# A graph layer's message gather: 40 rows a turn on SyncE in place of 32, 22 rows a pair on ScalarE in place of 20

**Profile.** How to read it: one execution, slowest core, us unless ns; L and a number is a source line. 1 busy time by engine, 2 the same in 40 slices (tenths; PEclk the granted TensorE clock), 3 DMA queues, 4 the chain that set the end, 5 groups by cost and what they waited for, 6 DMA issues and landing times.

```text
span 2852.2 us, 50293 instructions
## 1 busy us (share of the span) xinstructions
PE 1636.2 (57%) x12878; PEld 1314.4 (46%) x12879; DVE 1040.5 (36%) x3151; ACT 791.1 (28%) x923; POOL 1519.3 (53%) x1611
## 2 busy tenths in 40 slices
PE   1426556656556556555555566566565655555567
PEld 1425444444445444444444454454444444444456
DVE  2634333333323333333333333333333333333336
ACT  0534222222222222222222222222222222222234
POOL 7153556556555565565565565555555655655640
PEclk6757676767676777776767776676767777767779
DMA  4441222222222221222222222222222222222220
GB/s 146 135 158 42 55 58 69 52 62 70 57 61 60 65 69 51 65 68 58 58 69 58 62 62 59 68 59 58 69 61 60 64 57 65 64 57 65 64 63 26
DMA packets 122524, 190.41 MB, mean 67 GB/s; under 512 B 36900, under 2 KB 70408, under 8 KB 122108
## 3 DMA queue, kind: packets, MB, share of 16 engines
q0 software_dynamic: 51392, 105.35, 14.4%
q1 hardware_dynamic: 63164, 79.86, 9.4%
q10 hardware_dynamic: 7680, 1.98, 0.3%
HBM read 174.25 MB, written 12.80 MB: 66 GB/s over the span
## 4 chain that ended last, share of the span: by engine, by line
ACTq 41%; issue 25%; ACT 17%; another core or an unknown queue 12%; DVE 2%; PE 2%; DVEq 0%
ACTq L582 38%; ACT TB L599 8%; ACT TB L593 4%; ACT TB L596 3%; ACTq L571 2%; ACT XG L488 1%; PE PW L873 1%; DVE XG L777 1%; ACT TF L609 1%; DVE SCR L635 0%; DVE TB L656 0%; PE PA L892 0%; ACTq L592 0%; DVEq L739 0%
## 5 line engine op out<-in xcount | busy, mean ns | idle before, releaser
L466 POOL DMA_INDIRECT XG<-xp_scratch,IX x1542 | 1458.3, 946 | 1230.4 <-PE PA L892 601.8
L735 DVE SCALAR_TENSOR_TENSOR TB<-PX,TB 128x1024 f32<-128x1024 f32 x208 | 254.4, 1223 | 1315.7 <-issue 857.2
L873 PEld LDWEIGHTS PW<-W,TB 128*128 128x128 f32 x3314 | 668.1, 281 | 31.5
L593 ACT ACTIVATE TB<-PX 128x1024 f32<-128x1024 f32 x208 | 212.7, 1022 | 1661.5 <-remote 852.0
L873 PE MATMUL PW<-W,TB 128*128 128x128 f32 x3314 | 660.6, 365 | 0.0
L892 PE MATMUL PA<-OH,XG 128*64 128x64 f32 x6408 | 385.9, 255 | 341.2 <-issue 339.6
L870 PE MATMUL PW<-BPB,ones 128*128 128x512 bf16 x415 | 221.4, 533 | 562.9 <-issue 434.4
L892 PEld LDWEIGHTS PA<-OH,XG 128*64 128x64 f32 x6408 | 310.4, 164 | 413.0 <-issue 394.1
L777 DVE SCALAR_TENSOR_TENSOR XG<-PW,CC,XG 128x128 f32<-128x128 f32 x1602 | 450.9, 341 | 43.3 <-remote 43.3
L870 PEld LDWEIGHTS PW<-BPB,ones 128*128 128x128 bf16 x415 | 43.3, 104 | 696.5 <-issue 693.1
L857 PE MATMUL PX<-AT,W 51*128 51x256 f32 x1662 | 318.1, 515 | 2.6 <-ACT XG L488 2.6
(11 more groups left out here) (103 smaller groups left out, 610.3 us busy)
## 6 DMA issues: line engine op xcount, KB each, us to landing
HA<-xp_scratch ACTq DMA_DIRECT2D x3840, 0.5 KB
HT<-xp_scratch SPq DMA_DIRECT2D x3092, 0.5 KB
AT<-attr_t SPq DMA_DIRECT2D x206, 200.0 KB
XG<-xp_scratch,IX POOLq DMA_INDIRECT x1542, 4.0
AG<-zero SPq DMA_DIRECT2D x1, 6400.0 KB
xp_scratch<-XG SPq DMA_DIRECT2D x24, 256.0 KB, 2.4
XR<-x SPq DMA_DIRECT2D x24, 256.0 KB
out<-XR SPq DMA_DIRECT2D x24, 256.0 KB
```

Source lines behind the costliest of these rows:

```text
L466: e.indirect_dma_start(XG[q % XG_N][0:p, k * D:(k + 1) * D], None, xp, bass.IndirectOffsetOnAxis(ap=IX[0:p, t0 + k:t0 + k + 1], axis=0)).t ...
L593: e.activation(T, PXP[pair % 2][:, :], ACT.Abs).then_inc(s_ab, 1)
L735: e.scalar_tensor_tensor(out=T, in0=PXP[pair % 2][:, :], scalar=0.0, in1=T, op0=ALU.max, op1=ALU.add).then_inc(s_h, 1)
L873: ins = e.matmul(P[0:p, k * D:(k + 1) * D], TB[q % TB_N][:, k * TILE:k * TILE + p], W2[:, :], start=False, stop=(k == n - 1), skip_group_c ...
```

**Starting point.**

| | before |
|---|---|
| median of 3 runs | 2852.83 us (2852.63 to 2858.5) |
| the profiled execution | 2854.03 us, span 2852.2 us |
| PE, DVE, ACT, POOL busy | 1636.2, 1040.5, 791.1, 1519.3 us |
| granted TensorE clock, mean | 0.718 |
| GpSimd gathers from `xp_scratch` | 1542, mean 946 ns, 0.3 us between two |
| single-row DMAs of ScalarE (`HA`) | 3840 |
| single-row DMAs of SyncE (`HT`) | 3092 |
| waits of ScalarE's Abs for "remote" | 852.0 us in 84 waits |
| waits of GpSimd's gathers for the sums on TensorE | 601.8 us in 133 waits |
| waits of SyncE's attribute loads in the loop | 36.5 us for "remote", 26.9 us for TensorE |

**Task.**

```python
h = relu(layernorm(x))                                  # x: 12500 x 128
C = 0.5 * (cos(edge_weight * PI / 10) + 1)              # 212500 edges
W = (ssp(edge_attr @ mlp_w1 + mlp_b1) @ mlp_w2 + mlp_b2) * C[:, None]   # edge_attr: 212500 x 50
xp = h @ lin1_w
agg = segment_sum(xp[src] * W, dst, num_segments=12500) # dst is sorted
out = ssp(agg @ lin2_w + lin2_b) @ lin_w + lin_b        # ssp(x) = softplus(x) - log 2
return x + out
```

**Modification.**

`ROWS` goes from 32 to 40 and SyncE's turn loads its addresses in two groups of 20 from a table laid out by turns. `PAIR_ROWS` goes from 20 to 22, with four rows behind Abs, four behind Exp and 14 behind Ln. The number of tiles fetched by SyncE goes from 25 (the last of 20 rows) to 31, of tiles fetched by ScalarE from 30 to 33; GpSimd gathers nine tiles less. Which passes have such a tile (`HQ`, `AQ`) follows from the two constants.

```diff
--- before.py
+++ after.py
@@ -68,16 +68,17 @@
     return t0, n, last
 
 
-ROWS = 32
-NH = (NCH - 3 - 2) * ROWS // TILE
-HQ = {18 + (j + 1) * TILE * CHQ // ROWS: j for j in range(NH) if 18 + (j + 1) * TILE * CHQ // ROWS < NQ - 2}
+ROWS = 40
+TURNS = NCH - 3
+HQ = {18 + -(-(j + 1) * TILE // ROWS) * CHQ: j for j in range((TURNS - 2) * ROWS // TILE)}
+HQ = {q: j for q, j in HQ.items() if q < NQ - 2}
 HQ[NQ - 2] = len(HQ)
 HAND = sorted(HQ)
 NH = len(HAND)
 END = (NH - 1) * TILE + quad(NQ - 2)[2]
 
 
-PAIR_ROWS = 20
+PAIR_ROWS = 22
 FIRST = 8
 NA = (NQ - 14 - FIRST) // 2 * PAIR_ROWS // TILE
 AQ = {FIRST + 2 * -(-(j + 1) * TILE // PAIR_ROWS) + 3: j for j in range(NA)}
@@ -150,7 +151,7 @@
         OH = [sb(f"OH{i}", [128, 2 * QT, WIN]) for i in range(OH_N)]
         HALF = sb("HALF", [128, 1])
         MID = sb("MID", [128, 2])
-        SI = sb("SI", [NH, TILE], i32)
+        SI = sb("SI", [TURNS, ROWS], i32)
         SA = sb("SA", [AB, 2 * PAIR_ROWS], i32)
         HT = [sb(f"HT{i}", [128, D]) for i in range(HT_N)]
         HA = [sb(f"HA{i}", [128, D]) for i in range(HA_N)]
@@ -410,24 +411,25 @@
                 n = len(range(i, NNC, ST_N))
                 e.wait_ge(s_xs[i], 16 * n + (16 if (NNC - 1) % ST_N == i else 0))
 
-            def fetch(a, b):
-                n = a
-                while n < b:
-                    j, p = n // TILE, n % TILE
-                    m = min(8 - n % 8, b - n)
-                    if p == 0 and j >= HT_N:
-                        e.wait_ge(s_sc, HAND[j - HT_N] + 1)
+            def fetch(turn):
+
+                for h in range(0, ROWS, ROWS // 2):
+                    n0 = turn * ROWS + h
+                    if n0 >= END:
+                        return
                     _, at = nc.values_load_multi_w_load_instructions(
-                        SI[j:j + 1, p:p + m], engines=[mybir.EngineType.SP], min_val=0, max_val=ROW * (NODES - 1),
+                        SI[turn:turn + 1, h:h + ROWS // 2], engines=[mybir.EngineType.SP], min_val=0, max_val=ROW * (NODES - 1),
                     skip_runtime_bounds_check_because="src holds node numbers, which are below NODES")
-                    for i, v in enumerate(at):
-                        e.dma_start(HT[j % HT_N][p + i:p + i + 1, :].bitcast(u8), row(v)).then_inc(s_r[j % HT_N], 16)
-                    n += m
+                    for n, v in zip(range(n0, END), at):
+                        j, p = n // TILE, n % TILE
+                        if p == 0 and j >= HT_N:
+                            e.wait_ge(s_sc, HAND[j - HT_N] + 1)
+                        e.dma_start(HT[j % HT_N][p:p + 1, :].bitcast(u8), row(v)).then_inc(s_r[j % HT_N], 16)
 
             c = r = 0
             for k in range(AT_N, NCH):
                 load(k)
-                fetch(min(END, (k - AT_N) * ROWS), min(END, (k - AT_N + 1) * ROWS))
+                fetch(k - AT_N)
                 while c < NNC and (k - AT_N) * CHQ >= starts(c) + 6:
                     store(c)
                     c += 1
@@ -591,17 +593,17 @@
                     if i >= TB_N:
                         e.wait_ge(s_w, i - TB_N + 2)
                     e.activation(T, PXP[pair % 2][:, :], ACT.Abs).then_inc(s_ab, 1)
-                    fetch(3)
+                    fetch(4)
                     e.wait_ge(s_ab, pair + 1)
                     e.activation(T, T, ACT.Exp, scale=-1.0).then_inc(s_ex, 1)
-                    fetch(3)
+                    fetch(4)
                     e.wait_ge(s_ex, pair + 1)
                     e.activation(T, T, ACT.Ln, scale=0.5, bias=HALF[:, :]).then_inc(s_ln, 1)
                 if i == FLAG_STEP:
                     far()
                 if i >= FIRST and i % 2 == 0:
                     numbers((i - FIRST) // 2)
-                    fetch(PAIR_ROWS - 6)
+                    fetch(PAIR_ROWS - 8)
                 if i in LOG_STEP:
                     c = LOG_STEP[i]
                     n0, w, _ = nodes(c)
@@ -1080,7 +1082,7 @@
         "eye": _np.eye(D, dtype=_np.float32),
         "due": _np.array([512 * sum(done_by(c) < q for c in range(NNC - 1)) for q in range(NQ)], _np.float32),
         "src_a": turns(tiles(g["src"]).T[[q * QT + 1 for q in A_HAND]], AB, 2 * PAIR_ROWS),
-        "src_h": _np.ascontiguousarray(tiles(g["src"]).T[[quad(q)[0] for q in HAND]]),
+        "src_h": turns(tiles(g["src"]).T[[quad(q)[0] for q in HAND]], TURNS, ROWS),
         "zero": _np.zeros((NWIDE * WIDE,), _np.float32),
         "one": _np.ones((1, CHQ // 2 * QE), _np.float32),
         "win": _np.tile(_np.arange(WIDE, dtype=_np.float32), (TILE, 1)),
```

**After the run.** The edit cost 6.1% of the run time.

The kernel got slower: a median of 3031.87 us (3023.98 to 3041.43, 8 runs) against 2858.25 us (2852.63 to 2862.1, 8 runs) in the same sessions. The ratio is 1.0609, with a 95% interval of 1.0589 to 1.0629. That is 173.6 us, or 1.7 us on each of SyncE's 101 turns. The profiled execution has a span of 3040.8 us, and the mean granted TensorE clock is 0.701 (before 0.718).

The account below looks back on a forecast made before the run. The prediction took ScalarE's queue issuing single rows as the loop's main bound. It summed 2852.8 + 30 (ScalarE's fourth rows) + 40 (SyncE) - 10 (GpSimd) to about 2910 us, range 2848 to 3010, chance of slower 0.75.

Parts of the forecast that it names:

- ScalarE's issuing as the bound: In the loop, ScalarE's queue issuing single rows and the "issue" pieces make 66% of the chain, ScalarE's own work 17%.
- SyncE as a side cost of 40 us: SyncE's 8 more rows a turn, less saved register loads, beyond its spare time: +0.4 us a turn on average, 40 us.
- SyncE's room: SyncE needs up to 4 us more in a turn where it has about 1 us to spare.
- 2.4 to 5.6 us forecast for eight rows: SyncE's eight more rows in each turn of four passes, at 0.3 to 0.7 us each.
- says as much in a sentence: SyncE's attribute loads come two turns early, which buffers, but not a steady excess.
- The turn: In the loop, a pair of passes lasts about 12.2 us, a SyncE turn of four passes about 24.4 us.
- The saved register loads: Two register loads fewer in each SyncE turn give back perhaps 1 to 2 us.
- ScalarE's term: Fourth rows beside the first two activations hold back the next by some 0.12 us; a third absorbed, +30 us.
- GpSimd's nine gathers: GpSimd loses nine gathers, about 11 us, of which little counts as it is ahead; the sum takes off 10 us.
- some 5 us from quicker issuing: Slow row issuing seems to go with GpSimd's activity; fewer gathers give back some 5 us.

**Why the prediction was wrong.**

The forecast was slower, 2910 us with a range up to 3010 us; measured was 3031.87 us. The direction held. The mechanism held only in part: the forecast had ScalarE's issuing as the bound and SyncE as a side cost of 40 us, but after the change ScalarE's queue makes 1% of the chain that ended last (41% before) and SyncE's 54%. One term was far too small, and another was missing.

- **The main cause is the number of rows that SyncE issues.** With SyncE's part alone (40 rows a turn in place of 32, ScalarE untouched) the kernel took 3103.2 us against 2888.87 us, 7.6% more, with SyncE's queue and the "issue" pieces making 91% of the chain and TensorE waiting 506.6 us for the attribute loads. With the new table but 32 rows it took 2884.87 us, 0.2% less, so it is the rows and not the table.
- **SyncE's room was misjudged; this is the step that failed.** The forecast gave SyncE "about 1 us to spare" in a turn, and booked 0.4 us a turn, 40 us in all. SyncE's part alone cost 2.1 us a turn (214.3 us over 101 turns), near to the lower end of the 2.4 to 5.6 us forecast for eight rows. The room was about as thought: SyncE's attribute loads waited 63.4 us in the loop before, 0.6 us a turn. What was wrong was to book a steady excess as if the attribute loads, which come two turns early, could take it up. Such a buffer takes up a late turn; against a steady excess it is used up once, and then every turn is as long as SyncE needs: 28.3 us after the change, 26.0 us before. The forecast says as much in a sentence and doesn't put it into the sum. With the numbers at hand it could have: eight rows at the quick pace of 0.32 us, less 0.2 us of register loads and the 0.6 us of room, are 1.7 to 1.8 us a turn, about 175 us. That is an estimate; the change measured 173.6 us, and SyncE's part alone 214.3 us.
- **The turn was taken too short.** The forecast had 12.2 us for a pair and 24.4 us for a turn. ScalarE's Abs came every 12.9 us on average, and SyncE's turn took 26.0 us. Nothing in the outcome hangs on it.
- **The saved register loads were booked too high.** The forecast gave them 1 to 2 us a turn. Two loads of 20 take 1.45 us each and four of 8 took 0.77 us each (medians): 2.9 against 3.1 us, 0.2 us a turn. All of SyncE's loads together took 226 us after and 236 us before.
- **It isn't the attribute loads in SyncE's stream.** With those issued by ScalarE, SyncE's part alone took 3014.32 us (4.4% over before), and SyncE still needed 28.9 us a turn, against 28.8 us with the loads in it. The time that came back goes with SyncE's first row, which came 80 us earlier.
- **ScalarE's term had the wrong thing in it.** 30 us were booked for the fourth rows beside the first two activations, which hold back the next activation. They do so by 0.2 us each, but with 20 rows placed four, four and 12 the kernel took 2845.31 us against 2857.95 us, 0.4% less: what they hold back is less than what two rows fewer behind Ln give.
- **What was left out is ScalarE's register load.** It went from a median of 1.47 us to 3.05 us, in 192 pairs. ScalarE's part alone (22 rows a pair, placed four, four and 14, with SyncE at 32 rows a turn) took 2988.94 us, 3.4% over before. With 22 addresses loaded at once but rows placed three, three and 16 it was 3.7%. With the table padded, so that every second load starts 96 bytes into its row and not 88, the loads of 5.0 us became 2.0 us and the loss fell to 1.8%. About half of what ScalarE's part costs is thus the place in the table; the forecast had taken the register load for a constant.
- **GpSimd's nine gathers.** The sum takes 10 us off for them, though the forecast's own words (11 us, of which little counts, and some 5 us from quicker issuing) don't add up to 10. No run took just them away. With 371 gathers fewer a kernel bound by SyncE gained about 1.05 us for each; nine would be some 9 us by that, an estimate, and by way of SyncE's rows and not of GpSimd's own time.

The two parts don't add up: 7.6% and 3.4% apart, 6.1% together. Once SyncE's queue is the chain (it makes 54%, ScalarE's 1%), ScalarE's slow loads lie beside it. Why ScalarE's part even makes SyncE's loss smaller, by more than its three gathers less can give, is open. That SyncE's rows go faster while ScalarE is held up in its load isn't borne out by the trace after: while GpSimd gathers, they start 0.80 us apart on average during those loads and 0.71 us apart otherwise, and while it pauses 0.35 us either way.

**What to carry to other kernels.**

An engine that issues DMAs is full when its turn has no waits left, whatever its "busy" says: count the length of its turn from the timeline, and set against it rows times the time of one in the company that it has. A buffer ahead of such an engine hides a late turn, never a longer one. When a batch of register loads changes its size, look at where in its row each load begins and time it: two spare places took 3 us off every second load. Then look at how much of that the kernel's time gives back: here it was a sixth.

**What the runs showed of the hardware.**

**Issuing one row has a quick and a slow pace, and the slow one goes with GpSimd's gathers, on SyncE above all.** In the trace after, GpSimd pauses from 1417.49 to 1429.58 us:

```profile
1416.55 0.94 POOL L468 DMA_INDIRECT XG<-xp_scratch,IX  x1 [0.30 <-issue]
1429.58 0.94 POOL L468 DMA_INDIRECT XG<-xp_scratch,IX  x1 [12.08 <-PE PA L894]
```

In that pause ScalarE issues its 14 rows in 4.48 us, 0.32 us each, where the 14 rows at 1457.87 us take 8.87 us, with GpSimd gathering for most of that time:

```profile
1411.08 1.12 ACTq L584 DMA_DIRECT2D HA<-xp_scratch  x4
...
1412.33 1.20 ACTq L584 DMA_DIRECT2D HA<-xp_scratch  x4
...
1418.71 4.48 ACTq L584 DMA_DIRECT2D HA<-xp_scratch  x14
...
1457.87 8.87 ACTq L584 DMA_DIRECT2D HA<-xp_scratch  x14
```

The chain, which runs through SyncE, shows the same (start, length): pieces of 0.70 us that last until 1.6 us after the end of the last gather, rows of 0.23 us with 0.1 us between them in the pause, and 0.80 and 0.70 us again once gathers are back:

```profile
1415.55 0.71 SPq L427
...
1418.40 0.70 issue
...
1420.65 0.23 SPq L427
1420.97 0.23 SPq L427
...
1430.89 0.80 SPq L427
...
1432.45 0.70 SPq L427
```

The two engines are not hit alike. Taken over all rows of the trace after that follow one another with nothing but the address between them, SyncE's start 0.36 us apart on average while GpSimd pauses and 0.77 us apart while it gathers; ScalarE's start 0.36 and 0.44 us apart (before: 0.37 and 0.78, 0.38 and 0.48). ScalarE often keeps the quick pace beside gathers: its two groups of four rows at 1411.08 and 1412.33 us took 1.12 and 1.20 us with GpSimd gathering throughout. Why it is spared more than SyncE, these runs don't tell.

This fits both sizes above. GpSimd gathers for 1948 us in the trace before and for 1938 us after, so the stretch of slow issuing is nearly the same, and added rows fall where it pauses: of the 768 rows that SyncE has more, 645 do. So the eight rows more a turn, with ScalarE as before, cost 2.1 us, 0.27 us each, near the quick pace and not the slow one. And with 371 of GpSimd's gathers left out, at 40 rows a turn, the kernel took about 390 us less, though SyncE gathers nothing itself. I had expected 0.7 us for each from the rates alone and got 1.05 us; the rest isn't explained. The Trainium skill, page "DMA: Bandwidth & Descriptors", section "Issuing engines are not separate DMA queues", says that DMAs of several engines run on the same 16 DMA engines and interleave, and that spreading them only saves the sequencer's time to initiate them, which is usually small beside the DMA itself. The runs agree with the first part in that gathers issued by one engine slow another's; they don't show whether this comes about in the 16 DMA engines. As to the last, no run here shows how long a row takes to land, but with rows of 512 bytes the time to initiate them, 0.3 to 0.7 us each, is what bounds the kernel.

**A register load isn't priced by its number of values alone.** On SyncE 8 values took 0.77 us and 16 took 1.23 us; 20 took 1.45 to 1.47 us on SyncE and on ScalarE alike (medians). All these loads start at multiples of 16 bytes of their row, and they come to about 0.057 us a value and 0.3 us besides. On ScalarE 22 values from byte 0 took 1.9 to 2.0 us, from byte 88 about 5.0 us, from byte 96 about 2 us; 11 values took 1.46 us from byte 0, and 2.4 to 2.7 us from bytes 44, 88 and 132. Every start tried that isn't a multiple of 16 bytes was slow; 22 and 11 values from byte 0, counts that aren't a multiple of four, took about 0.4 to 0.5 us more than the sum above gives. Which of several such rules it is, these runs don't tell; that the start alone can cost 3 us, the table with 24 places for each pair's 22 addresses shows: byte 96 in place of byte 88, and nothing else changed. The same page, section "Latency and other measured facts", gives about 600 ns as the floor of a `tensor_load`; the load of 8 values, 0.77 us in the median, agrees with it.
